# First loads reordered, and the norm-bias product and gate transposes moved into the patch embedding

**Trace summary.** The page is one execution under the profiler, slowest core; times in us unless marked ns, Lnnn a source line. Parts: engine busy times, 40 slices in busy tenths (PEclk is TensorE's granted clock), DMA queues, the critical chain, the costliest instruction groups (busy, mean ns, idle before and its releaser), DMA issues.

```text
span 608.6 us, 10694 instructions
## 1 busy us (share of the span) xinstructions
PE 531.3 (87%) x3532; PEld 435.6 (72%) x3533; DVE 253.6 (42%) x802; ACT 221.4 (36%) x520; POOL 170.7 (28%) x278
## 2 busy tenths in 40 slices
PE   1899988898898989764899999999999999999950
PEld 1698974565666566553566789989889999999950
DVE  3333535799999999655101111111111111111106
ACT  1463623444444443210222222323234444344423
POOL 1000012558676767345001112112211111111110
PEclk9899995999999999655799999999999999999995
DMA  7643890000000000002964445576767986898819
GB/s 203 211 139 105 278 382 13 1 1 29 14 28 14 26 13 28 15 26 69 303 170 138 131 142 164 141 223 178 215 186 211 279 254 184 259 270 238 275 48 293
DMA packets 66328, 89.71 MB, mean 147 GB/s; under 512 B 21734, under 2 KB 35792, under 8 KB 66278
## 3 DMA queue, kind: packets, MB, share of 16 engines
q1 hardware_dynamic: 61716, 81.12, 44.3%
q0 software_dynamic: 3792, 7.42, 3.6%
q10 hardware_dynamic: 770, 0.54, 0.5%
HBM read 70.52 MB, written 18.55 MB: 146 GB/s over the span
## 4 chain that ended last, share of the span: by engine, by line
PE 54%; DMA 18%; DVE 18%; issue 7%; POOL 1%; ACT 1%; DVEq 0%; SPq 0%; POOLq 0%; ACTq 0%
PE PS L941 19%; PE PS L931 10%; DMA results<-arena 9%; PE PS L949 5%; DMA slots<-pad 5%; PE PS L731 4%; PE PS L796 3%; DVE kblk L1088 3%; PE PS L959 2%; DVE probs L1156 2%; DMA arena<-in_L_tok_w_dram 2%; PE PS L920 2%; PE PS L720 2%; DVE mx L1141 2%; PE PS L794 1%
## 5 line engine op out<-in xcount | busy, mean ns | idle before, releaser
L941 PE MATMUL PS<-arena,W 128*128 128x128 f32 (+12 forms) x1024 | 163.6, 308 | 0.0
L941 PEld LDWEIGHTS PS<-arena,W 128*128 128x128 f32 x1024 | 140.1, 191 | 17.3 <-issue 9.6
L512 POOL DMA_INDIRECT results<-arena x48 | 45.8, 953 | 257.9 <-DVE arena L1311 120.7
L660 ACT ACTIVATE arena<-PS,b12s 128x128 f32<-128x128 f32 (+12 forms) x128 | 50.8, 397 | 166.8 <-PE PS L941 166.8
L1304 DVE TENSOR_SCALAR arena<-PS,b3s 64x128 f32<-64x128 f32 (+12 forms) x32 | 12.2, 380 | 165.4 <-PE PS L949 165.4
L931 PE MATMUL PS<-arena,W 96*128 96x128 f32 (+12 forms) x512 | 79.5, 309 | 1.2 <-DVE arena L1298 1.2
L931 PEld LDWEIGHTS PS<-arena,W 96*128 96x128 f32 x512 | 70.7, 193 | 7.0 <-issue 3.2
L655 ACT ACTIVATE arena<-PS,b12s 128x128 f32<-128x128 f32 (+12 forms) x128 | 50.8, 397 | 27.2 <-PE PS L931 20.0
L731 PE MATMUL PS<-tokwT,arena 128*128 128x192 f32 x256 | 46.0, 335 | 1.7 <-DVE arena L1040 0.9
L731 PEld LDWEIGHTS PS<-tokwT,arena 128*128 128x128 f32 x256 | 42.9, 196 | 2.4 <-issue 1.8
L949 PE MATMUL PS<-arena,W 128*64 128x128 f32 (+12 forms) x256 | 42.5, 309 | 0.0
(11 more groups left out here) (195 smaller groups left out, 738.4 us busy)
## 6 DMA issues: line engine op xcount, KB each, us to landing
W<-in_L_ffn_W_dram SPq DMA_DIRECT2D x32, 1024.0 KB, 5.9
W<-in_L_ffn_W_dram SPq DMA_DIRECT2D x32, 384.0 KB, 4.1
slots<-pad SPq DMA_DIRECT2D x1, 9312.0 KB, 29.7
arena<-in_x_dram SPq DMA_DIRECT2D x16, 512.0 KB, 3.6
W<-in_L_ffn_W_dram SPq DMA_DIRECT2D x32, 128.0 KB
W<-results SPq DMA_DIRECT2D x3, 768.0 KB, 6.1
arena<-slots SPq DMA_DIRECT2D x10, 194.0 KB, 2.6
arena<-slots SPq DMA_DIRECT2D x19, 97.0 KB, 2.3
```

The costliest lines, as they stand in the source:

```text
L512: pool.indirect_dma_start(out=results, out_offset=bass.IndirectOffsetOnAxis(ap=xs[k % 4][0:rows, c, D:D + 1].bitcast(u32), axis=0), in_=yb ...
L660: act.activation(h2b[:, m, 0:W], PS[:, L2_BANKS[m], 0:W], ACT.Gelu, bias=b12s[:, 4 + m, k:k + 1]).then_inc(sem("g2"), 1)
L941: ins = pe.matmul(PS[:, L2_BANKS[m], 0:W], W2[slot][:, q, m * P:(m + 1) * P], h1b[:, q, 0:W], start=(q == 0), stop=(q == 3))
```

**Timings so far.**

| what | value |
|---|---|
| median of 3 runs (lowest, highest) | 609.09 us (607.99, 612.4) |
| profiled execution, its own time | 610.36 us |
| its span | 608.6 us |
| mean granted TensorE clock | 0.927 |
| TensorE busy | 531.3 us, 87% |
| VectorE, ScalarE, GpSimd busy | 253.6, 221.4, 170.7 us |
| one block copy out of PSUM, L1040 and L549, mean | 1,086 and 1,096 ns |
| TensorE busy in 40 slices | 1899988898898989764899999999999999999950 |
| its granted clock in tenths | 9899995999999999999655799999999999999995 |

**Task.**

```python
h = einsum('bld,td->blt', patchify32(x), tok_w) + tok_b      # 32 images, 64 patches of 1024 pixels, width 192
h = concat([cls_tok, h], axis=1)                              # 65 tokens per image
xn = norm_scale * layernorm(h) + norm_bias
qkv = xn @ W_attn + b_attn                                    # 12 heads of 16, rotary, causal, with sink
h = h + (attention(qkv) @ W_proj + b_proj) * rezero
# top 2 of 32 experts by layernorm(h) @ gate_w.T, each with W1, W2, W3, Wl
h = h + moe(layernorm(h))
```

**Change tried.** The identity is loaded apart from the rest of the constant table, and pixel block 0 right behind it; the patch weights go first on ScalarE's queue, and all further loads of both queues are issued once they have landed. TensorE turns block 0 ahead of the patch weights. VectorE makes two of the four copies of the turned patch weights. The gate transposes and the norm-bias product (`small_weights`) come after the turning of block 8, VectorE's scaling of the attention weights at block 5, and its row add (`attention_bias`) behind its copy of block 8. The class token's transposes wait for that add.

```diff
 SyncE
-            sp.dma_start(cst[:, :], table).then_inc(sem("cst_in"), 16)
-            sp.dma_start(tokw[:, :, :], tok_w...).then_inc(sem("tokw_in"), 16)
-            for n in range(2):
+            sp.dma_start(cst[:, 0:P], table[:, 0:P]).then_inc(sem("ident_in"), 16)
+            sp.dma_start(raw[0][:, :], x_v[0:P, 0, :]).then_inc(sem("raw_in0"), 16)
+            sp.wait_ge(sem("tokw_in"), 16)
+            for n in range(1, 4):
                 sp.dma_start(raw[n][:, :], x_v[0:P, n, :]).then_inc(sem(f"raw_in{n}"), 16)
+            sp.dma_start(cst[:, P:C_END], table[:, P:C_END]).then_inc(sem("cst_in"), 16)
+            # then tokb, gw, wp (3 loads), sinkb; before: sinkb, wp, gw, tokb, raw[2], raw[3]
 ScalarE
+            act.dma_start(tokw[:, :, :], tok_w...).then_inc(sem("tokw_in"), 16)
             act.dma_start(h[:, 0, :], cls_tok...).then_inc(sem("cls_in"), 16)
+            act.wait_ge(sem("tokw_in"), 16)
             act.dma_start(wa[0:HALF, :, :], ...)
...
             sort_pixels(0)
-            for q in range(4):
+            sort_pixels(1)
+            def turn_patch_weights(q):
                 act.wait_ge(sem("tokw_t"), q + 1)
                 act.activation(tokwT[:, 2 * q:2 * q + 2, :], PS[:, q, 0:2 * D]..., ACT.Copy).then_inc(sem("tokwT"), 1)
-            act.wait_ge(sem("tokw_t"), 5)
-            act.activation(gwT[:, :, :], ...).then_inc(sem("tokwT"), 1)
-            sort_pixels(1)
-            # identb, earlier, causal: now at n == 3
...          # in the loop over n, behind the copy of block n:
+                    if n == 0:
+                        turn_patch_weights(0)
+                        turn_patch_weights(2)
                     if n + 2 < 2 * GROUPS:
                         sort_pixels(n + 2)
                     if n == GROUPS:
+                        act.wait_ge(sem("tokw_t"), 5)
+                        act.activation(gwT[:, :, :], ...).then_inc(sem("tokwT"), 1)
                         act.wait_ge(sem("cls_pe"), 1)
 TensorE
             def class_token():
                 pe.wait_ge(sem("cls_xhat"), 1)
-                pe.wait_ge(sem("pix_a"), GROUPS)
-                pe.wait_ge(sem("pix_v"), GROUPS)
+                pe.wait_ge(sem("tokwT"), 3)
+                pe.wait_ge(sem("was"), 3)
...
+            def small_weights():
+                pe.wait_ge(sem("pix_a"), GROUPS)
+                pe.wait_ge(sem("pix_v"), GROUPS)
+                pe.wait_ge(sem("gw_in"), 16)
+                # two gate transposes
+                ins.then_inc(sem("tokw_t"), 1)
+                pe.wait_ge(sem("wa_in"), 64)
+                pe.wait_ge(sem("tokwT"), 3)
+                # norm-bias product, four matmuls
+                ins.then_inc(sem("tokw_t"), 1)
-            # patch weights turned, then pixels(0), gate transposes, norm-bias product
+            # pixels(0), then patch weights turned
             for n in range(2 * GROUPS):
...
                     if n + 1 < 2 * GROUPS:
                         pixels(n + 1)
+                    if n == GROUPS - 1:
+                        small_weights()
                     embed(n)
 VectorE
+                    if n == 0:
+                        for q in (1, 3):
+                            dve.wait_ge(sem("tokw_t"), q + 1)
+                            dve.tensor_copy(tokwT[:, 2 * q:2 * q + 2, :], PS[:, q, 0:2 * D]...).then_inc(sem("tokwV"), 1)
+                    if n == 5:
+                        attention_weights()
+                    if n == GROUPS:
+                        attention_bias()
```

More of the change, by code:

```diff
@@ L314, in _ @@
         def _(sp):
-            sp.dma_start(cst[:, :], table).then_inc(sem("cst_in"), 16)
-            sp.dma_start(tokw[:, :, :], tok_w.rearrange("(c p) n -> p c n", p=HALF)).then_inc(sem("tokw_in"), 16)
-            for n in range(2):
+            sp.dma_start(cst[:, 0:P], table[:, 0:P]).then_inc(sem("ident_in"), 16)
+            sp.dma_start(raw[0][:, :], x_v[0:P, 0, :]).then_inc(sem("raw_in0"), 16)
+            sp.wait_ge(sem("tokw_in"), 16)
+            for n in range(1, 4):
                 sp.dma_start(raw[n][:, :], x_v[0:P, n, :]).then_inc(sem(f"raw_in{n}"), 16)
-            sp.dma_start(sinkb[:, :], sinks.rearrange("(a n) -> a n", a=1).broadcast_to([P, HEADS])).then_inc(sem("sink_in"), 16)
+            sp.dma_start(cst[:, P:C_END], table[:, P:C_END]).then_inc(sem("cst_in"), 16)
+            sp.dma_start(tokb[:, :], tok_b.rearrange("(a n) -> a n", a=1).broadcast_to([P, D])).then_inc(sem("rows_in"), 16)
+            sp.dma_start(gw[:, :], gate_w).then_inc(sem("gw_in"), 16)
             sp.dma_start(wp[0:HALF, :, :], w_proj.rearrange("(c p) n -> p c n", p=HALF)).then_inc(sem("wp_in"), 16)
@@ L322, in _ @@
             sp.dma_start(rez[:, :], rezero.rearrange("(a n) -> a n", a=1).broadcast_to([HALF + 1, 1])).then_inc(sem("wp_in"), 16)
[L323 to L326, removed]
+            sp.dma_start(sinkb[:, :], sinks.rearrange("(a n) -> a n", a=1).broadcast_to([P, HEADS])).then_inc(sem("rows_in"), 16)
             for n in range(4, 2 * GROUPS):
@@ L518, in _ @@
         def _(act):
+            act.dma_start(tokw[:, :, :], tok_w.rearrange("(c p) n -> p c n", p=HALF)).then_inc(sem("tokw_in"), 16)
             act.dma_start(h[:, 0, :], cls_tok.rearrange("a b d -> (a b) d").broadcast_to([P, D])).then_inc(sem("cls_in"), 16)
+            act.wait_ge(sem("tokw_in"), 16)
             act.dma_start(wa[0:HALF, :, :], w_attn.rearrange("(c p) n -> p c n", p=HALF)).then_inc(sem("wa_in"), 16)
@@ L531, in _ @@
             sort_pixels(0)
-            for q in range(4):
+            sort_pixels(1)
+            def turn_patch_weights(q):
                 act.wait_ge(sem("tokw_t"), q + 1)
                 act.activation(tokwT[:, 2 * q:2 * q + 2, :], PS[:, q, 0:2 * D].rearrange("p (g n) -> p g n", g=2), ACT.Copy).then_inc(sem("tokwT"), 1)
-            act.wait_ge(sem("tokw_t"), 5)
-            act.activation(gwT[:, :, :], PS[0:HALF, 7, 2 * P:2 * P + 64].rearrange("p (c e) -> p c e", c=2), ACT.Copy).then_inc(sem("tokwT"), 1)
-            sort_pixels(1)
[L540 to L543, removed]
             for hf in range(2):
@@ L550, in _ @@
                                    PS[:, 4 + 2 * (n % 2), :].rearrange("p (j t) -> p j t", j=4), ACT.Copy).then_inc(sem("pix_a"), 1)
+                    if n == 0:
+                        turn_patch_weights(0)
+                        turn_patch_weights(2)
                     if n + 2 < 2 * GROUPS:
                         sort_pixels(n + 2)
+                    if n == 3:
+                        act.wait_ge(sem("cst_in"), 16)
+                        act.activation(identb[:, :], ident, ACT.Copy).then_inc(sem("tab"), 1)
+                        act.activation(earlier[:, :], cst[:, C_TRI:C_TRI + P], ACT.Copy).then_inc(sem("tab"), 1)
+                        act.activation(causal[:, :], cst[:, C_CAUSAL:C_CAUSAL + HH * KEYS], ACT.Copy).then_inc(sem("tab"), 1)
                     if n == GROUPS:
+                        act.wait_ge(sem("tokw_t"), 5)
+                        act.activation(gwT[:, :, :], PS[0:HALF, 7, 2 * P:2 * P + 64].rearrange("p (c e) -> p c e", c=2), ACT.Copy).then_inc(sem("tokwT"), 1)
                         act.wait_ge(sem("cls_pe"), 1)
@@ L673, in _ @@
         def _(pe):
[L674 to L681, removed]
             def project_in(src, to_qk, to_v):
@@ L699, in class_token @@
                 pe.wait_ge(sem("cls_act"), 1)
-                pe.wait_ge(sem("was"), 3)
                 project_in(xT[0], c_qk, c_v).then_inc(sem("cls_pe"), 1)
@@ L712, in pixels @@
                 pe.wait_ge(sem("blocks"), n + 1)
-                if n == 1:
-                    pe.wait_ge(sem("was"), 3)
                 if n == GROUPS + 1:
@@ L729, in embed @@
                 for t in range(8):
+                    if n == 0 and t % 2 == 0:
+                        pe.wait_ge(sem("tokwT" if t % 4 == 0 else "tokwV"), 1 + t // 4)
                     ins = pe.matmul(PS[:, t // 2, (t % 2) * D:(t % 2 + 1) * D], pix[n % 2][:, t * P:(t + 1) * P], tokwT[:, g, :],
@@ L733, in embed @@
                 ins.then_inc(sem("embed"), 1)
-            pixels(0)
[L736 to L747, removed]
+            def small_weights():
+                pe.wait_ge(sem("pix_a"), GROUPS)
+                pe.wait_ge(sem("pix_v"), GROUPS)
+                pe.wait_ge(sem("gw_in"), 16)
+                for c in range(2):
+                    ins = pe.transpose(PS[0:HALF, 7, 2 * P + 32 * c:2 * P + 32 * c + 32], gw[:, c * HALF:(c + 1) * HALF], ident[0:EXPERTS, 0:EXPERTS])
+                ins.then_inc(sem("tokw_t"), 1)
+                pe.wait_ge(sem("wa_in"), 64)
+                pe.wait_ge(sem("tokwT"), 3)
+                for j in range(2):
+                    for c in range(2):
+                        ins = pe.matmul(PS[HALF:HALF + 1, 6 + j, 0:288], biasc[:, c:c + 1], wa[0:HALF, c, 288 * j:288 * (j + 1)],
+                                        start=(c == 0), stop=(c == 1), tile_position=(0, HALF))
```

(34 more changed lines are left out.)

**Outcome.** New time over old: 1.0107, so slower.

The changed kernel took 615.47 us (614.83 to 618.29, 7 runs) against 609.87 for the kernel before (607.99 to 612.4, 7 runs, of which the table above has three): a ratio of 1.0107, 95% interval 1.0081 to 1.0134. It is slower, by 5.6 us of medians and 6.5 by the ratio. The profiled execution took 618.29, with a span of 616.5, the slowest of the seven, so its rows overstate the loss by some 2 us. Its clock is 0.915, where the kernel before has 0.927.

What follows compares the result with a forecast made beforehand. The prediction took TensorE's embedding of sixteen pixel blocks, in the first 57 us, as the chain everything follows. Its terms, -8.9 + 4.9 + 4.4 = +0.4, plus 1.5 for the clock, led to 611.0 us, range 606.0 to 615.0.

Steps and rivals of the forecast that it cites:

- The direction of the lean: Whole kernel: predicted 611.0 us; chance of slower by over 1% 0.11, of faster by over 1% 0.07.
- this wait and the work behind it: Middle, before block 8: later row add adds 0.8 us, class token's transposes, copy and products behind it 3.3.
- The start: Kernel's start: first loads have little traffic beside them, so TensorE embeds from about 15.5 us, not 24.38; gain 8.9 us.
- The product's return: Middle, inside the embedding: gate copy wait 2.1 us, norm-bias product 2.4 at full clock, transposes 0.4; adds 4.9.
- The class token: Middle, behind the row add: 0.8 us for the later add, 3.3 for exposed work, 0.3 of hand-offs; adds 4.4.
- I add 1.5 for it: Embedding: TensorE's two new idle stretches, 2 and 4 us, may lower its clock; allowance 1.5 us.
- the pad fill and attention shift by as much as the embedding does: Behind the embedding: everything follows its chain, so its shift passes on to pad fill and attention; no separate term.

**Why the prediction was wrong.**

The forecast was 611.0 us in a range of 606.0 to 615.0, with a time within 1% as the likeliest; measured were 615.47 us, slower by 1.07%. The direction of the lean was right, its size was not.

**The main cause of the loss.** The class token's transposes and projection wait for VectorE's row add of the norm-bias product, and that add stands behind eight token adds and a block copy. TensorE idles 4.65 us for it, then does the class token's work alone, at the low clock (half of the high one). With that one instruction issued ahead of the token adds the kernel took 608.3 us, a ratio of 0.9993 to the kernel before where the change has 1.0107: about 7 us, more than the whole loss of 5.6 to 6.5. The prediction had this wait and the work behind it in its sum, but at their high-clock length.

**The start** was forecast as a gain of 8.9 us: embedding of the first pixel block, block 0, from 15.5. It began at 17.23, 1.7 us late. ScalarE issues four loads behind its wait for the patch weights and loads its function table only at 9.08, so that it sorts block 0 from 10.38. But block 0 was then embedded in 2.77 us where the kernel before took 4.52 at the low clock, which the forecast had not counted. The two misses cancel by luck: block 1 is embedded from 20.70, not 29.61, 8.9 earlier.

**The product's return** was forecast at 4.9 us: 2.1 idle for the gate copy, 2.4 for the product, 0.4 for the transposes. In the profiled run block 7 is embedded 6.1 us late: the idle was 2.01, the transposes 0.28, the product took 3.79 at the low clock. In the kernel with only the row add issued earlier, the same up to there, it took 2.10, which makes 4.4. With the gate copy issued earlier the kernel took 612.47 us, 2.9 less by the ratio.

**The class token** was forecast at 4.4 us, and costs 6.5 in the profiled run, from the start of block 7 to that of block 8 (12.6 for 6.1). The clock is 2.3 of it and the order 4.2: transposes and projection took 0.63, 2.93 and 1.49, at the high clock 0.38, 1.56 and 0.81. When twelve spare matmuls filled the wait, these rows came back to 0.42, 1.56 and 0.82.

**The step that failed** is the last term of the sum, "I add 1.5 for it", the allowance for the clock. In the profiled run, the slowest of seven, the low clock costs 1.7 in the product, 2.3 in the class token and 0.4 in the embedding of block 8, 4.4 us in all. The other terms hold: -8.9 at the start, 4.4 and 4.2 in the middle at the high clock, -0.3 together where the forecast has +0.4. With the low clock's 4.4 that makes the 4.1 us by which block 8 ends its embedding late (63.5 for 59.4); forecast were 1.9. The median run cannot be divided so finely; its loss is about 2 us smaller than the profiled one.

**A second step failed: the prediction put nothing for what lies behind the embedding.** It held that the pad fill and attention shift by as much as the embedding does. The pad fill did (issued at 67.70 for 63.59, 4.1 us late). Attention did not: VectorE's token adds of the second half began 4.2 us late, but the third tile's scores came 6.3 late, and here a second low-clock stretch, 112 to 123 us, fell on attention's first tiles. From those token adds to the third tile's scores the kernel before took 35.5 us, and the seven others 35.3 to 37.7. Why an execution has one stretch or two is open; it comes with kernels of either time (608.3 us with 37.3, 612.47 with 35.7). Another 1.4 us came behind attention in the profiled run, and no experiment was made on it.

The other kernels show that this is not only the profiled run's luck. With the row add issued earlier the token adds of the second half began 4.5 us ahead of the kernel before, and the time was level. With the row add and the gate copy both issued earlier they began 6.7 us ahead, and the time fell by 3.0 us by the ratio. With only the start changed they began 0.3 us late, and the time rose by 2.6. Reckoned so, with one execution's trace against the ratio of times, the change and each of its six variants lost between 0.9 and 5.9 us behind the embedding, the change itself 2.3. Within the profiled executions alone it is -0.6 to 3.8 us. What causes this loss is open.

**What to carry to other kernels.**

A job moved off the start of a kernel takes its consumers along: look in every engine's order for what now stands ahead of each link, here a block copy and a sort ahead of the gate copy, and nine instructions ahead of the row add. One instruction set ahead of bulk work that waits anyway turned 1.07% slower into level, two into 0.5% faster. A new idle stretch of TensorE costs its length, and may then bring the low clock, at which the rows behind it took nearly twice as long (2.93 us for 1.56). Here it came behind 4.65 us of idle in all three kernels, and behind 2.0 us in two of four. Sum those rows at both durations, rather than adding a round allowance.

**What the runs showed of the hardware.**

- Behind the same 2.0 us of idle, the same product ran at the high clock in two executions (2.10 us in both) and at the low one in two others (3.79 and 3.50). Behind 4.65 us the clock was low in all three executions in which the wait was left unfilled (2.93 us for the projection's first part), and high in the one in which spare matmuls filled it (1.56).
- A load of 24 KB, issued behind 2 MB on the same queue, landed after 7.5 us, and one of 411.5 KB, issued 1.4 us before it, after 8.0: its place in the queue, not its size, set its time.
- From the second half's token adds to the third tile's scores, with the same instructions in all eight kernels, one execution of each took between 35.3 and 37.7 us: 35.3 to 35.7 in the three with one low-clock stretch there, 36.1 to 37.7 in the five with two. The spread, 2.4 us, is as much as one of the effects sought. The single profiles alone would have given 7.9 us for a change of 5.6.
